# Maxima and softmax shift per block of 512 queries in a transformer kernel on one Trainium2 core

## The chip, the cores and the metric

The kernel runs on one core of one Trainium2 chip. Its time is the device time of one execution in microseconds. The core has TensorE (PE in the profile; PEld is its weight load), VectorE (DVE), ScalarE (ACT), GpSimd (POOL) and SyncE (SP), which here issues transfers. PSUM has eight banks of 512 fp32 columns.

## The reference, cut to what matters

x is 2048 tokens of 128 channels.

```python
x = x + linear_attention(layernorm(x))    # 16 heads of 8
x = x + swiglu(layernorm(x))
x = x + attention(layernorm(x))           # below
x = x + swiglu(layernorm(x))

def attention(x):   # reshaped to 16 heads of 64; b*n is 2048 in all
    q, k, v = split(x @ W_w.T + W_b)
    attn = softmax(q @ k.T * 64 ** -0.5)
    return (attn @ v) @ out_w.T + out_b
```

The reference's shapes in this case make it one sequence of 2048: every query sees every key. The weights of this attention are scaled so that scores are large; the maximum of each query's scores has to be subtracted before the exponential, and queries, keys, values and probabilities are held as a high and a low part.

## The kernel before

Everything before the attention (projections, linear attention, the first SwiGLU) and the SwiGLU behind it are the same in both kernels. The attention takes most of the time and goes in **ticks**. A tick handles one head, one block of 512 queries and two tiles of 128 keys; a head has HEAD = 32 ticks (four blocks of eight), so there are 512.

In a tick `tick(g, p, ...)`, with g the pair of heads and p the tick in it (0 to 63, shifted by ROT = 7):

- **TensorE** makes the scores (L618, L619, two tiles of keys, `scores`), and with `times_v` (L631, L633, L635) multiplies the probabilities of the tick LAG = 3 before with the values of the head. Between them it does up to three *side jobs*, `side(k)`: a score matmul for a maximum (`max`, L604), a projection to k and q of the next head (`proj`, three matmuls, L484 to L486), the transpose of the shift (`shift`, L606), the transposes of a finished output block (`turn`, L609) and its output projection (`out`, L611). The side jobs write to the three banks AUX_BANKS in turn, so TensorE can be three of them ahead of VectorE.
- **ScalarE** takes the exponential twice, in fp32 (L825) and fp16 (L829), from the 1024 score columns.
- **GpSimd** subtracts the two for the low part `p_lo` (L1195). VectorE does this in the ticks LOW_DVE = (29, 30) of a head (`low`, L1081), and in every third tick of the last head. At tick 8 GpSimd also scales and splits the weights of a coming head (`split_wkq`, L1177 to L1183).
- **VectorE** takes each side job from its bank (`take`): for a `max` it reduces 512 scores to one number per query (L1047); for a `proj` it splits the result into high and low parts (L1040, L1041). `o_divide` (L1088, L1089) divides a finished block by its sum. p32, p_hi and p_lo have four buffers (RING = 4).

A head has 64 maxima: 16 query tiles by four blocks of 512 keys. Those of the next head are made during the ticks 3 to 28 of the present one, two or three in a tick (`maxes_in`). When all 64 are there, VectorE reduces them to `row_max` and computes `neg_max` for 2048 queries (L1050, L1051), TensorE transposes it at tick SHIFT_AT = 29, VectorE adds a row of k (L1057), and SP places the row in `q2` (L399), where the score matmul adds it through a row of `k2` that holds a constant. TensorE waits for that transfer before the head's first scores. Maxima read the high part of k from `k1` and of q from `k2`, and the low part of k may overwrite part of `k1` only after them (`spread_lo`).

Ahead of the ticks a prologue projects head 0, makes its 64 maxima and its shift, and projects v for all heads: 32 products (`product`, L484 to L486, into banks 0 to 3), copied twice by ScalarE (L810, L814), with GpSimd taking the low parts (L1171). VectorE splits the weights of head 1 (L1017) and adds a bias to x (L1070) there. `ones_row(0)` (L1122, L1124) clears and fills a row of `k2` on GpSimd, between the low parts of the normalized x (L1152) and those of v; TensorE waits for it (L641).

SP's queue is in program order: `load_w`, `spread` (copies between the halves of the partitions), `spread_lo`, `place_shift`, `load_v`, `load_wo`.

## Time and profile before

| | us |
|---|---|
| median of 3 runs (lowest, highest) | 1456.04 (1453.92, 1456.43) |
| the profiled execution: its own time | 1449.83 |
| its span, first to last instruction | 1448.0 |
| busy in it: PE | 1349.1 (93%) |
| ACT | 1166.3 (81%) |
| POOL | 1134.7 (78%) |
| DVE | 1057.7 (73%) |
| mean granted clock of TensorE | 0.969 of full speed |

Busy time is a sum over the whole span; what bounds a stage is read from the stage. Durations of matmuls overlap, so the cost of one is read from the distance between starts.

### The profile page before, as it was taken

To read this page: it belongs to the slowest core of one execution; us is meant where nothing else is said; L and a number is where in the kernel's file an instruction comes from. 1 tells how busy PE (TensorE), PEld (TensorE's weight loads), DVE (VectorE), ACT (ScalarE), POOL (GpSimd) and SP (SyncE) were. 2 spreads that over 40 slices of the span, in tenths; PEclk is the share of its full clock that TensorE was granted. 3 is DMA by queue.
4 is the path that set the end of the run, shared out by engine and by line. 5 is a ranking of instruction groups with operands and counts; after the bars stand their busy time and mean duration, and the time that the engine had idled before them with its cause. 6 is when DMAs were issued, how large, how long until landed. Compare 5 with 4: busy or idle time off the path is not lost.

```text
span 1448.0 us, 37917 instructions
## 1 busy us (share of the span) xinstructions
PE 1349.1 (93%) x16382; PEld 853.6 (59%) x16382; DVE 1057.7 (73%) x1575; ACT 1166.3 (81%) x1196; POOL 1134.7 (78%) x618
## 2 busy tenths in 40 slices
PE   5799689999999999999999999999999999999988
PEld 1545345566656666666656665666566656666636
DVE  6744697787887878787778787887787878784333
ACT  1234369899898989898989898989898989899944
POOL 3314568889897979797979797979798979797745
PEclk8799899999999999999999999999999999999989
DMA  4000002010101010101010101010101010100000
GB/s 128 0 1 3 22 8 58 9 40 8 44 7 42 8 44 7 42 6 46 5 44 5 46 5 44 6 44 7 42 7 42 10 27 22 35 15 20 2 1 30
DMA packets 31336, 35.60 MB, mean 25 GB/s; under 512 B 8640, under 2 KB 22976, under 8 KB 31168
## 3 DMA queue, kind: packets, MB, share of 16 engines
q1 hardware_dynamic: 28800, 31.83, 8.1%
q8 instruction: 129, 2.11, 0.6%
q10 hardware_dynamic: 2368, 1.33, 0.3%
q14 instruction: 39, 0.32, 0.1%
HBM read 6.73 MB, written 1.05 MB: 5 GB/s over the span
## 4 chain that ended last, share of the span: by engine, by line
PE 78%; DVE 14%; POOL 4%; issue 3%; DMA 1%; ACT 1%; ACTq 0%; DVEq 0%; POOLq 0%
PE ps L604 14%; PE ps L618 13%; PE ps L619 13%; PE ps L633 8%; PE ps L635 8%; PE ps L631 8%; DVE maxes L1047 5%; POOL p_lo L1195 3%; DVE neg_max L1051 3%; PE ps L484 2%; PE ps L486 2%; PE ps L485 2%; PE ps L611 2%; PE ps L460 1%; DVE q L1041 1%
## 5 line engine op out<-in xcount | busy, mean ns | idle before, releaser
L1195 POOL TENSOR_TENSOR p_lo<-p,p_hi 128x1024 f16<-128x1024 f32 x472 | 995.1, 2136 | 155.4 <-ACT p_hi L829 146.2
L1047 DVE TENSOR_REDUCE maxes<-ps 128x1 f32<-128x512 f32 x1024 | 671.5, 689 | 120.2 <-PE ps L604 116.5
L825 ACT ACTIVATE p<-ps,exp_scale 128x1024 f32<-128x1024 f32 x512 | 576.4, 1126 | 101.7 <-PE ps L619 77.1
L829 ACT ACTIVATE p_hi<-ps,exp_scale 128x1024 f16<-128x1024 f32 x512 | 573.6, 1120 | 0.0
L631 PE MATMUL ps<-v_head,p_hi 128*128 128x65 f16 x4096 | 434.7, 194 | 3.4 <-POOL p_lo L1195 2.4
L633 PE MATMUL ps<-v_head,p_hi 128*128 128x64 f16 x4096 | 435.0, 196 | 0.0
L635 PE MATMUL ps<-v_head,p_lo 128*128 128x65 f16 x4096 | 432.7, 193 | 0.0
L631 PEld LDWEIGHTS ps<-v_head,p_hi 128*128 128x128 f16 x4096 | 383.2, 97 | 72.5 <-issue 20.2
L633 PEld LDWEIGHTS ps<-v_head,p_hi 128*128 128x128 f16 x4096 | 383.1, 98 | 56.0 <-issue 11.7
L618 PE MATMUL ps<-q,k 128*128 128x512 f16 x1024 | 392.4, 383 | 7.7 <-ACT p_hi L829 5.9
L604 PE MATMUL ps<-k 128*128 128x512 f16 x1024 | 386.3, 381 | 7.0 <-DVE maxes L1047 6.3
L619 PE MATMUL ps<-q,k 128*128 128x512 f16 x1024 | 391.7, 382 | 0.0
L635 PEld LDWEIGHTS ps<-v_head,p_lo 128*128 128x128 f16 x4096 | 383.8, 100 | 0.0
L604 PEld LDWEIGHTS ps<-k 128*128 128x128 f16 x1024 | 99.6, 98 | 109.4 <-DVE maxes L1047 15.2
L619 PEld LDWEIGHTS ps<-q,k 128*128 128x128 f16 x1024 | 100.8, 98 | 90.7 <-issue 2.5
L618 PEld LDWEIGHTS ps<-q,k 128*128 128x128 f16 x1024 | 100.6, 98 | 72.8 <-ACT p_hi L829 8.7
L1040 DVE TENSOR_SCALAR k<-ps,bkq 128x512 f16<-128x512 f32 x64 | 47.9, 748 | 52.4 <-PE ps L486 51.8
L1081 DVE TENSOR_TENSOR p_lo<-p,p_hi 128x1024 f16<-128x1024 f32 x40 | 49.3, 1248 | 49.2 <-ACT p_hi L829 47.3
L1152 POOL TENSOR_TENSOR xn_lo<-o_sb,xn_hi 128x512 fp32r<-128x512 f32 x12 | 14.9, 1276 | 66.4 <-ACT xn_hi L763 66.4
L1171 POOL TENSOR_TENSOR v_all<-p,v_all 128x512 f16<-128x512 f32 x32 | 36.9, 1167 | 20.1 <-ACT p L814 20.1
L1041 DVE SCALAR_TENSOR_TENSOR q<-ps,bkq,k 128x512 f16<-128x512 f32 x64 | 48.1, 751 | 2.3
L1063 DVE TENSOR_TENSOR xT_sb<-ps,xT_sb 128x512 f32<-128x512 f32 x32 | 22.1, 692 | 35.7 <-PE ps L611 35.7
(160 smaller groups left out, 1005.5 us busy)
## 6 DMA issues: line engine op xcount, KB each, us to landing
v_head<-v_all SPq DMA_DIRECT2D x16, 516.0 KB, 3.0
q<-k SPq DMA_DIRECT2D x64, 128.0 KB, 2.3
k<-k SPq DMA_DIRECT2D x64, 64.0 KB, 1.9
k<-q SPq DMA_DIRECT2D x64, 64.0 KB, 1.9
xT_sb<-in_xT SPq DMA_DIRECT2D x4, 256.0 KB, 6.8
wkq<-in_wkq SPq DMA_DIRECT2D x16, 64.0 KB, 2.0
out_xT<-xT_sb SPq DMA_DIRECT2D x4, 256.0 KB, 2.4
v_all<-in_wgu SPq DMA_DIRECT2D x2, 384.0 KB, 6.1
```

The costliest lines, as they stand in the source:

```text
L604: return pe.matmul(out, k1[i][:, t * P:(t + 1) * P], k2[i][:, cols(kb)], start=True, stop=True)
L618: pe.matmul(out, k1[i][:, k], q1[i][:, cols(qb)], start=True, stop=False)
L619: last = pe.matmul(out, k2[i][:, k], q2[i][:, cols(qb)], start=False, stop=True)
L631: pe.matmul(out, p_hi[:, p % RING, w], v_head[i][:, k, 0:DH + 1], start=(k == 0 and t == 0), stop=False, skip_group_check=True)
L633: pe.matmul(out[:, 0:DH], p_hi[:, p % RING, w], v_head[i][:, k, DH + 1:VW], start=False, stop=False, skip_group_check=True)
L635: last = pe.matmul(out, p_lo[:, p % RING, w], v_head[i][:, k, 0:DH + 1], start=False, stop=(k == NT - 1), skip_group_check=True)
L825: nc.scalar.activation(p32[:, p % RING, :], src, ACT.Exp, scale=exp_scale[:])
L829: nc.scalar.activation(p_hi[:, p % RING, :], src, ACT.Exp, scale=exp_scale[:]).then_inc(hi_done, 1)
L1041: nc.vector.scalar_tensor_tensor(q2[i][:, cols(b)], src, bkq[i][:], k1[i][:, cols(b)], ALU.add, ALU.subtract).then_inc(aux_used, 1)
L1047: ins = nc.vector.tensor_reduce(maxes[:, t, kb:kb + 1], src, AX, ALU.max).then_inc(aux_used, 1)
L1081: nc.vector.tensor_tensor(p_lo[:, p % RING, :], p32[:, p % RING, :], p_hi[:, p % RING, :], ALU.subtract).then_inc(lo_dve, 1)
L1195: nc.gpsimd.tensor_tensor(p_lo[:, p % RING, :], p32[:, p % RING, :], p_hi[:, p % RING, :], ALU.subtract).then_inc(lo_pool, 1)
```

## The change

- The shift is made per block of 512 queries. After each 16 maxima VectorE reduces four query tiles to `row_max` and `neg_max`, now four columns and fp16; TensorE turns them with an fp16 identity, VectorE copies four rows, SP places them for that block. Each block's first scores wait for its own shift. No row of k is added.
- Every tick from 0 to 499 has exactly two maxima, and they run MAX_AHEAD = 12 ticks ahead of the head's start plus tick: the first block of a head is done in tick 27 of the head before, the others in ticks 3, 11 and 19 of the head itself, with the shift jobs at ticks 29, 5, 13 and 21. The next head's projections stand at ticks 15 to 18.
- Maxima read q from tiles of their own (`qm`), so the low part of k goes to `k1` in one transfer without waiting for them.
- VectorE's low parts are at ticks 8 and 24; in ticks 500 to 511 every third. GpSimd's weight split stays at tick 8.
- The prologue makes 24 maxima instead of 64. Of the low parts of v GpSimd makes those of heads 0 to 7 and VectorE those of heads 8 to 15, from PSUM; ScalarE makes the fp32 copy for the former only. Head 1's weight split and the bias on x move to VectorE's ticks 1 and 3. GpSimd's fills of `k2`, the clearing of `qm` and an fp16 identity stand at the program's start.
- SP's order is written anew for this.

```diff
-PAIR = 64
+HEADS = 16
 HEAD = 32
-ROT = 7
-MAX_FROM = 3
-MAX_TO = 28
-MAXES = 64
-SIDE = 3
-SHIFT_AT = 29
+TICKS = HEADS * HEAD
+MAX_AHEAD = 12
+PROJ_AT = 15
 SPLIT_AT = 8
 H_RING = 5
 DOWN_BANK = (0, 1, 0, 3)
-LOW_DVE = (29, 30)
+LOW_DVE = (8, 24)
 KQ_LIMIT = 2.0 ** 11
 ONES = 2.0 ** 15
 AUX_BANKS = (5, 6, 7)
...
+def tick_jobs(t):
+    v, n = t % HEAD, t // HEAD
+    jobs = [("max", m // 64, m % 64) for m in range(2 * (t + MAX_AHEAD), 2 * (t + MAX_AHEAD) + 2)
+            if m // 64 < HEADS]
+    if PROJ_AT <= v < PROJ_AT + 4 and n + 1 < HEADS:
+        jobs.append(("proj", n + 1, v - PROJ_AT))
+    if v % 8 == 5 and (t + 3) // HEAD < HEADS:
+        jobs.append(("shift", (t + 3) // HEAD, (t + 3) // 8 % 4))
+    for kind, at in (("turn", 44), ("out", 46)):
+        i, rest = divmod(t - at, 8)
+        if i >= 0 and rest == 0 and i % 8 < 4 and i // 8 < HEADS // 2:
+            jobs.append((kind, i // 8, i % 8))
+    return tuple(jobs)
+FIRST_JOBS = tuple([("proj", 0, b) for b in range(4)] + [("max", 0, m) for m in range(2 * MAX_AHEAD)]
+                   + [("shift", 0, 0)])
+LAST = TICKS + 7
+JOBS = FIRST_JOBS + tuple(j for t in range(LAST) for j in tick_jobs(t))
+JOB_AT = {j: m for m, j in enumerate(JOBS)}
+def bank_of(m):
+    return 4 + m % 4 if m < len(FIRST_JOBS) else AUX_BANKS[(m - len(FIRST_JOBS)) % 3]
...
+def low_on_dve(t):
+    return t % 3 == 1 if t >= TICKS - MAX_AHEAD else t % HEAD in LOW_DVE
...
-        row_max = sb("row_max", [P, NT])
-        neg_max = sb("neg_max", [P, NT])
-        shift = sb("shift", [NT, P], F16)
+        row_max = sb("row_max", [P, 4])
+        neg_max = sb("neg_max", [P, 4], F16)
+        shift = sb("shift", [4, P], F16)
...
+            def spread(n):
+                i = n % 2
                 for b in range(NB):
                     cols = slice(b * BLK, (b + 1) * BLK)
                     sp.wait_ge(kq_split, n * NB + b + 1)
                     sp.dma_start(k2[i][DH:P, cols], k1[i][0:DH, cols]).then_inc(k2_in[b], 16)
+                    sp.dma_start(qm[i][DH:P, cols], k1[i][DH:P, cols]).then_inc(qm_in[b], 16)
                     if b % 2:
                         cols = slice((b - 1) * BLK, (b + 1) * BLK)
                         sp.dma_start(q1[i][0:DH, cols], k1[i][DH:P, cols]).then_inc(q1_in, 16)
                         sp.dma_start(q1[i][DH:P, cols], k1[i][DH:P, cols]).then_inc(q1_in, 16)
+                for b in range(NB):
+                    sp.wait_ge(qm_in[b], n * 16 + 16)
                 sp.wait_ge(q1_in, n * 64 + 64)
+                sp.dma_start(k1[i][DH:P, :], q2[i][0:DH, :]).then_inc(k_lo_in, 16)
...
+            def place_shift(n, b):
+                if b == 0:
+                    sp.wait_ge(k_lo_in, n * 16 + 16)
+                sp.wait_ge(shift_ready, 4 * n + b + 1)
+                sp.dma_start(q2[n % 2][0:1, b * BLK:(b + 1) * BLK].rearrange("o (t n) -> o t n", t=4), shift[:]
+                             ).then_inc(shift_in, 16)
+            load_w(0)
+            load_w(1)
+            spread(0)
             place_shift(0, 0)
+            sp.wait_ge(v_lo_done, NT)
+            sp.wait_ge(v_lo_dve, NT)
+            sp.wait_ge(ones_done, 5)
+            load_v(0)
             load_wo(0)
+            for n in range(HEADS):
+                if n + 1 < HEADS:
+                    if n:
+                        sp.wait_ge(pv_done, n * HEAD)
+                    load_v(n + 1)
+                place_shift(n, 1)
+                if n % 2 == 0 and n:
+                    sp.wait_ge(aux_used, JOB_AT[("out", n // 2 - 1, 3)] + 1)
+                    load_wo(n // 2)
+                if n + 2 < HEADS:
+                    load_w(n + 2)
+                place_shift(n, 2)
+                if n + 1 < HEADS:
+                    spread(n + 1)
+                place_shift(n, 3)
+                if n + 1 < HEADS:
+                    place_shift(n + 1, 0)
...
-                    return pe.matmul(out, k1[i][:, t * P:(t + 1) * P], k2[i][:, cols(kb)], start=True, stop=True)
+                    return pe.matmul(out, qm[i % 2][:, t * P:(t + 1) * P], k2[i % 2][:, cols(kb)], start=True, stop=True)
                 if kind == "shift":
-                    return pe.transpose(out[0:NT, 0:P], neg_max[:], ident)
+                    return pe.matmul(out[0:4, 0:P], neg_max[:], ident16[:], start=True, stop=True)
...
                 tile, w = slice(t * P, (t + 1) * P), slice(half * BLK, (half + 1) * BLK)
                 product(ps[:, i % 4, :], xn_hi[:, tile], xn_lo[:, tile], wv_hi[:, w], wv_lo[:, w]).then_inc(v_done, 1)
...
+                for m in first_maxes(i):
+                    side(m)
+            side(len(FIRST_JOBS) - 1)
+            def tick(t):
+                jobs = tick_jobs(t)
+                done = JOB_AT[jobs[0]] if jobs else 0
+                spare = 3 - len(jobs)
+                assert spare >= 0
+                if spare < 1:
+                    side(done)
+                if t < TICKS:
+                    if t % 8 == 0:
+                        pe.wait_ge(shift_in, (t // 8 + 1) * 16)
+                    if t < 2:
+                        pe.wait_ge(v_moved, NT)
+                        pe.wait_ge(v_lo_dve, NT)
                     else:
+                        pe.wait_ge(hi_done, t - 1)
+                    scores(t, 0)
+                if spare < 2:
+                    side(done + 1 - spare)
+                if t < TICKS:
+                    scores(t, 1)
+                if spare < 3:
+                    side(done + 2 - spare)
+                q = t - LAG
...
+                                     ps[:, i % 4, :].rearrange("p (h d) -> p h d", d=DH), ACT.Copy
+                                     ).then_inc(v_hi_done, 1)
+                if i % 2 == 0:
+                    if t >= 8:
+                        act.wait_ge(v_lo_done, t - 7)
+                    nc.scalar.activation(v32[:, t % 8, :], ps[:, i % 4, :], ACT.Copy).then_inc(v_moved, 1)
...
-                    if job[2] == 4 * NT - 1:
+                    if job[2] % 16 == 15:
+                        four = job[2] // 16
                         dve.wait_ge(aux_used, m + 1)
-                        link(nc.vector.tensor_reduce(row_max[:], maxes[:], AX, ALU.max))
+                        link(nc.vector.tensor_reduce(row_max[:], maxes[:, 4 * four:4 * four + 4, :], AX, ALU.max))
                         nc.vector.tensor_scalar(neg_max[:], row_max[:], -1.0 / ONES, shift_c[:], ALU.mult, ALU.add
                                                 ).then_inc(neg_max_ready, 1)
                 elif kind == "shift":
-                    if not (isinstance(n, int) and n < 0):
-                        dve.wait_ge(shift_in, n * 16 + 16)
-                    dve.wait_ge(k_row_in, 16 if isinstance(n, int) and n < 0 else n * 16 + 32)
-                    nc.vector.tensor_tensor(shift[:], src[0:NT, 0:P], shift[:], ALU.add).then_inc(aux_used, 1)
+                    if m >= len(FIRST_JOBS):
+                        dve.wait_ge(shift_in, (4 * n + job[2]) * 16)
+                    nc.vector.tensor_copy(shift[:], src[0:4, 0:P]).then_inc(aux_used, 1)
                     dve.wait_ge(aux_used, m + 1)
                     dve.sem_inc(shift_ready)
                 elif kind == "turn":
...
+            for i in range(2 * NT):
+                for m in first_maxes(i):
+                    take(m)
+                if i % 2:
+                    t = i // 2
+                    dve.wait_ge(v_hi_done, i + 1)
+                    nc.vector.tensor_tensor(v_all[:, 8:16, t, DH + 1:VW], ps[:, i % 4, :].rearrange("p (h d) -> p h d", d=DH),
+                                            v_all[:, 8:16, t, 0:DH], ALU.subtract).then_inc(v_lo_dve, 1)
+            take(len(FIRST_JOBS) - 1)
...
+                if t == 1:
+                    split_wkq(1, 32)
+                if t == 3:
+                    link(nc.vector.tensor_scalar(xT[:], xT[:], y_bias[:], None, ALU.add))
...
+            ones_row(0)
+            for i in range(2):
+                nc.gpsimd.memset(qm[i][0:DH, :], 0.0).then_inc(ones_done, 1)
+            pool.wait_ge(const_in, 16)
+            nc.gpsimd.tensor_copy(ident16[:], ident).then_inc(ident16_ready, 1)
...
+            for t in range(NT):
+                pool.wait_ge(v_moved, t + 1)
+                nc.gpsimd.tensor_tensor(v_all[:, 0:8, t, DH + 1:VW], v32[:, t % 8, :].rearrange("p (h d) -> p h d", d=DH),
+                                        v_all[:, 0:8, t, 0:DH], ALU.subtract).then_inc(v_lo_done, 1)
...
+                if t % HEAD == SPLIT_AT and 1 < t // HEAD + 1 < HEADS:
+                    split_wkq(t // HEAD + 1)
```

## Rows read from the trace of the kernel before

**Rows 1.** the page's part 4, the chain that ended last, by engine
```profile
PE 78%; DVE 14%; POOL 4%; issue 3%; DMA 1%; ACT 1%; ACTq 0%; DVEq 0%; POOLq 0%
```

**Rows 2.** sums by stretch: length, busy us (x instructions) of PE, PEld, DVE, ACT, POOL
```profile
512.20:1322.00 809.80, 788.92 (x10856) 510.74 (x10854) 643.09 (x978) 734.36 (x706) 707.95 (x370) 0.99 0.10 26
1322.00:1390.00 68.00, 59.91 (x963) 40.81 (x959) 19.78 (x25) 66.05 (x67) 49.68 (x24) 1.00 0.01 2
```

**Rows 3.** timeline of ScalarE, 313 to 318 us: start, duration, line
```profile
313.17 1.11 ACT L825 ACTIVATE p<-ps,exp_scale 128x1024 f32<-128x1024 f32 x1
...
315.20 1.11 ACT L825 ACTIVATE p<-ps,exp_scale 128x1024 f32<-128x1024 f32 x1
...
317.45 1.11 ACT L825 ACTIVATE p<-ps,exp_scale 128x1024 f32<-128x1024 f32 x1
```

**Rows 4.** timeline of ScalarE, first tick of all, then the last head's first two
```profile
220.51 1.12 ACT L825 ACTIVATE p<-ps,exp_scale 128x1024 f32<-128x1024 f32 x1
...
1322.11 1.13 ACT L825 ACTIVATE p<-ps,exp_scale 128x1024 f32<-128x1024 f32 x1
...
1324.10 1.15 ACT L825 ACTIVATE p<-ps,exp_scale 128x1024 f32<-128x1024 f32 x1
```

**Rows 5.** timeline of three engines, 574 to 585 us (in brackets: idle before, releaser)
```profile
574.78 6.32 POOL L1195 TENSOR_TENSOR p_lo<-p,p_hi 128x1024 f16<-128x1024 f32 x3
...
577.28 3.85 DVE L1051 TENSOR_SCALAR neg_max<-row_max,shift_c 128x16 f32<-128x16 f32 x1
...
577.10 1.11 ACT L829 ACTIVATE p_hi<-ps,exp_scale 128x1024 f16<-128x1024 f32 x1
...
584.17 1.11 ACT L825 ACTIVATE p<-ps,exp_scale 128x1024 f32<-128x1024 f32 x1 [3.96 <-PE ps L619]
```

**Rows 6.** line 1051 alone: duration ns min/median/max, first and last start
```profile
L1051 DVE TENSOR_SCALAR neg_max<-row_max,shift_c x16: 235/1627/3850, 213.6 to 1315.0; 128x16 f32<-128x16 f32 x16
```

**Rows 7.** timeline of GpSimd, 152 to 158 us
```profile
152.73 4.94 POOL L1152 TENSOR_TENSOR xn_lo<-o_sb,xn_hi 128x512 fp32r<-128x512 f32 x4 [15.92 <-ACT xn_hi L763]
```

**Rows 8.** timeline of TensorE: first projection, first v product and the second
```profile
161.37 0.76 PE L484 MATMUL ps<-xn_hi,wkq_hi 128*128 128x512 f32 x1 [10.15 <-POOL k L1124]
...
166.06 0.40 PE L484 MATMUL ps<-wv_parts,xn_hi 128*128 128x512 f32 x1
...
166.76 0.40 PE L484 MATMUL ps<-wv_parts,xn_hi 128*128 128x512 f32 x1
```

**Rows 9.** the page's part 5: busy us, mean ns of one, idle before
```profile
L1040 DVE TENSOR_SCALAR k<-ps,bkq 128x512 f16<-128x512 f32 x64 | 47.9, 748 | 52.4 <-PE ps L486 51.8
L1081 DVE TENSOR_TENSOR p_lo<-p,p_hi 128x1024 f16<-128x1024 f32 x40 | 49.3, 1248 | 49.2 <-ACT p_hi L829 47.3
```

**Rows 10.** timeline of VectorE and GpSimd, 168 to 214 us
```profile
172.65 2.11 DVE L1070 TENSOR_SCALAR xT_sb<-xT_sb,y_bias 128x2048 f32<-128x2048 f32 x1
174.79 38.49 DVE L1047 TENSOR_REDUCE maxes<-ps 128x1 f32<-128x512 f32 x64
...
168.18 8.65 POOL L1171 TENSOR_TENSOR v_all<-p,v_all 128x512 f16<-128x512 f32 x7 [5.72 <-ACT p L814]
```

**Rows 11.** the tile `shift`: its last transfer, time to issue (ns), and to landing
```profile
L399 SPq DMA_DIRECT2D q<-shift x16: 546/547/561, 214.5 to 1316.9; - x16
...
DMA to landing us min/median/max: 1.6/1.7/2.8
```

**Rows 12.** timeline of three engines, 1311 to 1317 us
```profile
1311.90 6.31 POOL L1195 TENSOR_TENSOR p_lo<-p,p_hi 128x1024 f16<-128x1024 f32 x3
...
1314.77 1.11 ACT L829 ACTIVATE p_hi<-ps,exp_scale 128x1024 f16<-128x1024 f32 x1
...
1314.96 1.18 DVE L1051 TENSOR_SCALAR neg_max<-row_max,shift_c 128x16 f32<-128x16 f32 x1
```

**Rows 13.** timeline of GpSimd, 241 to 244 us: first split operation, next low part
```profile
242.21 0.19 POOL L1177 TENSOR_TENSOR bkq<-bkq,kq_scale 128x1 f32<-128x1 f32 x1
...
243.60 2.14 POOL L1195 TENSOR_TENSOR p_lo<-p,p_hi 128x1024 f16<-128x1024 f32 x1
```

More of the change, by code:

```diff
@@ L110, in max_operands, with low_count @@
     return 4 * four + t, kb
-def low_on_dve(p, last):
-    if last and HEAD <= p:
-        return p % 3 == 1
-    return p % HEAD in LOW_DVE
+@cache
+def low_on_dve(t):
+    return t % 3 == 1 if t >= TICKS - MAX_AHEAD else t % HEAD in LOW_DVE
+@cache
+def low_count(t, dve):
+    return sum(low_on_dve(q) == dve for q in range(t + 1))
 def block_program(nc, a):
@@ L734, in _ @@
+            for t in range(LAST):
+                tick(t)
+            layernorm(3, lambda b: (aux_used, len(JOBS)))
             swiglu(1, 3)
@@ L841, in _ @@
+            act.wait_ge(v_lo_done, NT)
+            act.wait_ge(scale_ready, 1)
+            for t in range(TICKS):
+                tick(t)
             layernorm(3)
@@ L1030, in _, with take @@
             layernorm(2)
-            def take(job, bank, m, n):
+            def take(m):
+                job = JOBS[m]
                 dve.wait_ge(aux_done, m + 1)
-                src = ps[:, bank, :]
-                kind, i = job[0], job[1]
+                src = ps[:, bank_of(m), :]
+                kind, i, n = job[0], job[1] % 2, job[1]
                 if kind == "proj":
```

411 lines of the change are left out of this document (111 added, 300 removed).

## The prediction

> **What bounds the kernel now.** I read the chain of waits first, then the sums by stage, then the timeline of single ticks. The chain is 78% TensorE and 14% VectorE [rows 1]. The sums by stage show TensorE with hardly an idle moment in the middle of the attention (788.9 of 809.8 us), ScalarE and GpSimd close behind it (734 and 708 us), and in the last head, which has no maxima to make, ScalarE full instead (66.1 of 68 us) [rows 2]. So a tick lasts as long as the larger of TensorE's work and ScalarE's.
>
> The timeline gives the price of a tick. A tick with two maxima took 315.20 - 313.17 = 2.03 us, one with three 317.45 - 315.20 = 2.25 [rows 3]: a maximum costs TensorE 0.22 us, and 1.59 us are left for scores and values. A tick without maxima takes ScalarE's pace, 1324.10 - 1322.11 = 1.99 [rows 4]. GpSimd's low part takes 2.1 us a tick (6.32 us for three back to back) [rows 5]. It is slower than a tick of two maxima, and only the ticks that VectorE takes over let it catch up.
>
> The second thing to see is where the ticks stop. At 577.28 VectorE's small `neg_max`, 16 elements per partition, took 3.85 us. GpSimd ran back to back until 574.78 + 6.32 = 581.10, and `neg_max` ended at 581.13. TensorE needed it for the shift, and ScalarE then had nothing to read for 3.96 us before 584.17 [rows 5]. The same instruction alone takes 0.24 us, its median is 1.63, and 3.85 came seven times, in every other head [rows 6]. It waits for GpSimd's instruction to end.
>
> **The change, part by part.** The sum is made on the profiled execution: span 1448.0, time 1449.8 us. The median of the runs shown is 1456.0, 6.2 above it, which I add at the end.
>
> *Prologue.* Before, GpSimd cleared `k2` and filled its first row behind the low parts of `xn`; TensorE sat idle 10.15 us, released by that fill, and began its projection at 161.37 [rows 8]. These fills now stand at the program's start, where GpSimd waits for loads anyway; each 512 columns are projected as their low part arrives, the last at 152.73 + 4.94 = 157.7 [rows 7]. The clearing of the two `qm` tiles and the fp16 identity stand at the program's start too; what would uncover them is the load of the feed-forward weights coming early, and I take 0. VectorE splits four projections at two instructions of 0.75 us and some 0.1 of waiting each, 1.7 us apiece [rows 9], and being the slower of the two is done near 162.4 instead of 169.7.
> Then VectorE bound the old stage: 64 maxima took 38.49 us, 0.60 each [rows 10]. Now there are 24, and 16 low parts of v on VectorE, which I take at 0.65 each (nearest row: a maximum, also 512 elements from PSUM, 0.60 to 0.69). While the 24 maxima run, two v products cost VectorE 6 x 0.60 + 0.65 = 4.25 us. Four such pairs make 17. I let them start at 165.5, when product 6 is done, so they end at 182.5. The nine pairs after them are bound by the products and ScalarE's copies. A product takes 166.76 - 166.06 = 0.70 [rows 8], so nine pairs are 12.6 to 13.1 us: 195.6. The shift matmul, its copy (0.3 us) and a transfer (0.55 to issue and 1.7 to land [rows 11]) follow, then scores. First exponential at about 198.4, where it was 220.5 [rows 4]: **-22**. Bounds: -15 if the mixed stage runs 40% over, -26 if the v work hides all but the shift.
> Head 1's weight split and the bias on x (2.11 us [rows 10]) move from here to VectorE's ticks 1 and 3. There each of these instructions may have to wait for the end of a GpSimd instruction, as the bias add did (asked for at 172.65 while GpSimd worked through seven in 8.65 us), and those are now 2.1 us and not 1.2 long. Four such waits are 8 us, less the 1.5 ticks (3 us) of maxima that the three PSUM banks let TensorE run ahead: **+5**, once. If other gaps of GpSimd serve them, +1.
>
> *Ticks.* The number of maxima per head stays 64; 40 of the first head's go to the last head, under ScalarE's 1.99: 20 ticks at 2.03, **+1**. Per head:
> - Six ticks had no maxima. In three of them TensorE had 1.59 of work in 1.99, 0.4 idle each. These 1.2 us are now filled: 15 x -1.2 = **-18**.
> - The wait of the whole head's shift at its end goes. A block's maxima are done two ticks before its shift matmul, and that three ticks (6 us) before use. The way from there is two maxima and a copy on VectorE (about 2.4 us), then 0.55 + 1.7 on the queue: 4.7 of 6.1 us. Seven stops of 3.96 us go: **-28**.
> - The four ticks of projection now have two maxima each. TensorE needs 2.03 + 0.70 = 2.73 us, VectorE 2 x 0.60 + 1.7 = 2.9, and the division for the output stands behind the last. I add 1.1 us a head: 15 x 1.1 = **+16**. With nothing it is 0; before, three of these ticks had no maxima and did not load VectorE so.
> - SP: each block's shift stands behind other transfers. The tightest is the fourth. After the last projection come two transfers and two of `q1`, then the wait for all of them, the low part of k, and then this shift: about 9.5 us from tick 19 (1.7 of splitting, 2.2 to issue four, 2 to land, 0.6 and 0.55 to issue two, 1.7 to 2.8 to land, estimates from [rows 11]), and it is needed at tick 24, 11 us on. I take 0: the spare 1.5 us hide it, and without them it costs what is missing.
> - The four-fold `neg_max`, 64 instead of 16. TensorE does not wait for it at once. It stops only when VectorE, held, has not read the maximum whose bank it needs, which is in the tick with the shift two ticks on, some 2.5 us after the request. A wait to the end of one GpSimd instruction (1.3 to 2.1 us) hides there. I add **+4** for heads where it doesn't quite.
>
> Sum: -22 + 5 + 1 - 18 - 28 + 16 + 4 = -42: 1449.8 - 42 = 1407.8, and 6.2 for the median: **1414 us**, 2.9% faster.
>
> *The rule that speaks against it.* At 1314.96 `neg_max` was asked for while GpSimd ran three instructions from 1311.90 to 1318.21 without a break, and it was through after 1.18 us, between the second and the third [rows 12]. At 577.28 it was passed over at one such boundary and waited for the second [rows 5]. The Trainium skill, page SBUF — State Buffer, section Who interferes with whom, says that GpSimd and a VectorE instruction in a two-port mode share one pair of ports as an exclusive lock and that the second to ask blocks until the first has finished. By the Trainium skill, page VectorE: DVE Perf Modes, section What auto-detection actually checks, an even count from SBUF to SBUF qualifies whatever its type, so four elements with an fp16 result would not escape; no row here has that form. By that rule alone the wait is one instruction and the sum stays at 1414; the row of 3.85 says it can be more, and that is the first rival.
>
> **Rivals.**
> *GpSimd passes VectorE over (slower).* Passed over, VectorE comes in only when GpSimd runs dry, that is when TensorE and ScalarE have stopped: 3.96 us lost each time. What decides is how late GpSimd is. It loses 2.10 - 2.03 = 0.07 us a tick. Where `neg_max` got through, the third low part started at 1311.90 + 2 x 2.09 = 1316.08 on a result ready at 1314.77 + 1.11 = 1315.88, 0.2 us late [rows 12]; where it was passed over, at 574.78 + 2 x 2.09 = 578.96 on one ready at 578.21, 0.75 late [rows 5]. The bad place is tick 11. At tick 8 GpSimd splits weights (243.60 - 242.21 = 1.4 us [rows 13]), and at tick 9 VectorE's low part (1.25 us [rows 9]) may hold it up in turn. That leaves it 0.6 us late or more at tick 9 and 0.7 to 1.5 at tick 11, in the 14 heads that split. 14 x 4.4 (3.96 and a deeper drain) = 62: 1476 us. In half of these heads only, 31: 1445. For it: a lateness like that of the seven rows. Against: v's low parts on GpSimd ran seven in a row (168.18 + 8.65 [rows 10]), VectorE asked in their midst, and the bias add got through in 2.11 us.
> *Passed over wherever GpSimd runs back to back:* three of four blocks, 48 x 3.96 = 190: 1604. Row 1314.96 speaks against it.
> *The queue is the new wait.* If the fourth shift lands 2 us late, 16 x 2 = 32 come back: 1446.
> *The prologue gives half:* 1425, if v's low parts on VectorE cost as much as the maxima saved.
>
> **How the numbers follow.** Forecast with small misses (1396 to 1435), the half prologue among them: 0.48. Passed over at tick 11 in all 14 heads (1460 to 1495): 0.25; in half of them (1435 to 1455): 0.12. Queue late: 0.05. Passed over everywhere: 0.06. More gained than I see, under 1396: 0.04. The likeliest case's own range is 1398 to 1432. To hold 8 in 10 the range must take in the passed-over heads: 1398 to 1486. This kernel can be told from itself to about 0.2%, 3 us. Faster: 0.48 + 0.04, nearly all of the queue case (0.04) and two thirds of the half case (0.08), 0.01 of the full one: 0.65. Same: the slices of these cases next to 1456, 0.04. Slower: the rest, 0.31.
>
> **What would show it.** First exponential near 198; steps of 2.03 us in all ticks but those of projection, output and turn; heads of some 71 us where the average was (1322.11 - 220.51) / 15 = 73.4 [rows 4]; no idle time of ScalarE of 4 us. `neg_max` at most 2.2 us each. The forecast is wrong if `neg_max` shows 4 us or more at tick 11 with TensorE idle behind it, or if ticks 15 to 19 take over 3 us each.

## The result and the profile after

The changed kernel takes 1436.5 us (median of 4 runs, 1430.7 to 1439.8), the kernel before 1455.0 (1449.7 to 1456.4): ratio 0.9875, 95% interval 0.9833 to 0.9917. It is faster, by 18.5 us (1.25%) where 42 were forecast; the time lies inside the range given, 22.5 us above the 1414 forecast. The profiled execution took 1435.3 us.

The page's chain, the sums of two stretches (columns as in [rows 2]), and ScalarE's timeline through a plain pair of ticks and then the ticks of a projection:

```profile
PE 68%; DVE 24%; ACT 3%; issue 2%; DMA 1%; POOL 0%; DVEq 0%; ACTq 0%; SPq 0%
```
```profile
280.79:1309.98 1029.19, 1008.61 (x13833) 639.23 (x13832) 863.68 (x1373) 929.21 (x898) 916.17 (x477) 1.00 0.11 28
1309.98:1433.10 123.12, 110.65 (x1176) 70.80 (x1174) 65.24 (x97) 87.20 (x101) 87.37 (x48) 0.99 0.04 15
```
```profile
280.79 1.11 ACT L745 ACTIVATE p<-ps,exp_scale 128x1024 f32<-128x1024 f32 x1
...
282.82 1.11 ACT L745 ACTIVATE p<-ps,exp_scale 128x1024 f32<-128x1024 f32 x1
...
396.67 1.11 ACT L745 ACTIVATE p<-ps,exp_scale 128x1024 f32<-128x1024 f32 x1 [0.63 <-PE ps L552]
...
399.32 1.11 ACT L745 ACTIVATE p<-ps,exp_scale 128x1024 f32<-128x1024 f32 x1 [0.54 <-PE ps L552]
...
402.17 1.11 ACT L745 ACTIVATE p<-ps,exp_scale 128x1024 f32<-128x1024 f32 x1 [0.73 <-PE ps L552]
...
405.18 1.11 ACT L745 ACTIVATE p<-ps,exp_scale 128x1024 f32<-128x1024 f32 x1 [0.89 <-PE ps L552]
```

A plain tick is 2.03 us, as forecast, and no idle time of 4 us is left in the middle (ScalarE's longest between heads 1 and 14 is 1.33 us). But VectorE's share of the chain has gone from 14% [rows 1] to 24%, and the last steps around the projections (ticks 18, 19 and 20 of head 2) are 2.65, 2.85 and 3.01 us. VectorE's timeline there, and the one line `neg_max` (its columns as in [rows 6]):

```profile
397.77 0.74 DVE L955 TENSOR_SCALAR k<-ps,bkq 128x512 f16<-128x512 f32 x1
398.55 0.75 DVE L956 SCALAR_TENSOR_TENSOR q<-ps,bkq,k 128x512 f16<-128x512 f32 x1
399.44 0.18 DVE L1005 RECIPROCAL rden<-ps 128x4 f32<-128x4 f32 x1
399.66 0.42 DVE L1006 TENSOR_TENSOR o_sb<-ps,rden 128x256 f32<-128x256 f32 x1
400.00 1.28 DVE L962 TENSOR_REDUCE maxes<-ps 128x1 f32<-128x512 f32 x2
401.32 0.17 DVE L966 TENSOR_REDUCE row_max<-maxes 128x4 f32<-128x16 f32 x1
401.52 2.15 DVE L967 TENSOR_SCALAR neg_max<-row_max,shift_c 128x4 f16<-128x4 f32 x1
403.58 2.47 DVE L962 TENSOR_REDUCE maxes<-ps 128x1 f32<-128x512 f32 x4
```
```profile
L967 DVE TENSOR_SCALAR neg_max<-row_max,shift_c x64: 230/1428/2153, 180.0 to 1351.5; 128x4 f16<-128x4 f32 x64
```

VectorE has no idle moment: four projections (the last is shown), the division, the block's maximum and `neg_max` follow each other, and at the end four maxima have piled up behind `neg_max`; TensorE has three banks for such jobs. `neg_max` takes at most 2.15 us; the wait of 3.85 [rows 6] is gone.

Who TensorE waited for, over the whole execution (us, times, longest), before the experiments:

```profile
PEld ps L537 <- DVE maxes L962: 35.0, 62, 3.9
PEld ps L539 <- issue: 27.5, 64, 0.8
...
PEld ps L564 <- DVE o_sb L1006: 19.8, 23, 1.4
```

Three suspects, each of which gets its own experiment: VectorE late with a maximum (line 537), a gap without a named cause ahead of each shift's weight load (line 539), and VectorE late with a block's division (line 564).

Where the 14.9 us of span went, stretch by stretch. The stretches are cut at the last layer norm's output (line 871, now 785) and at first exponentials:

| stretch | before | after | difference | forecast |
|---|---|---|---|---|
| start to the layer norm's output | 151.30 | 154.72 | +3.4 | 0 |
| from there to the first exponential | 69.21 | 51.03 | -18.2 | -22 |
| head 0 | 72.18 | 75.04 | +2.9 | +1 |
| heads 1 to 14 | 1029.42 | 1029.19 | -0.2 | -22 |
| last head and the rest | 125.85 | 123.12 | -2.7 | +1 |

The forecast's shares: heads 1 to 14 have six of the seven stops (-24), and fourteen fifteenths of the filled ticks (-17), the projections (+15) and the waits of `neg_max` (+4). The differences in the first and last stretch can't be told from the spread between executions: in the traces below the first ranges from 151.2 to 156.6 (151.3 and 156.1 in two of the kernel before, with the same code in it) and the last from 121.5 to 126.0. Heads 1 to 14 agree between traces to 0.1 us wherever their code is the same (0.3 for e7 and e9), so they are the measure in what follows.

### The profile page after: what moved, and what is told of

Same layout as the page of the kernel before. It is cut to its first block, busy times and chain, and to the rows that moved or that the text cites. A ratio compares the mean times of both kernels' runs of the same rounds, so it can differ in the third digit from the quotient of the medians.

```text
span 1433.1 us, 38465 instructions
## 1 busy us (share of the span) xinstructions
PE 1349.8 (94%) x16430; PEld 842.4 (59%) x16430; DVE 1114.1 (78%) x1730; ACT 1153.7 (81%) x1180; POOL 1146.1 (80%) x610
## 3 DMA queue, kind: packets, MB, share of 16 engines
q10 hardware_dynamic: 2368, 1.33, 0.3%
## 4 chain that ended last, share of the span: by engine, by line
PE 68%; DVE 24%; ACT 3%; issue 2%; DMA 1%; POOL 0%; DVEq 0%; ACTq 0%; SPq 0%
PE ps L537 12%; PE ps L551 12%; PE ps L552 12%; DVE maxes L962 9%; PE ps L564 7%; PE ps L566 7%; PE ps L568 6%; DVE q L956 3%; DVE neg_max L967 3%; DVE k L955 3%; PE ps L544 2%; PE ps L417 2%; PE ps L419 2%; PE ps L418 1%; PE ps L393 1%
## 5 line engine op out<-in xcount | busy, mean ns | idle before, releaser
L1104 POOL TENSOR_TENSOR p_lo<-p,p_hi 128x1024 f16<-128x1024 f32 x477 | 1006.6, 2134 | 138.7 <-ACT p_hi L748 136.0
L748 ACT ACTIVATE p_hi<-ps,exp_scale 128x1024 f16<-128x1024 f32 x512 | 567.1, 1108 | 0.0
L564 PE MATMUL ps<-v_head,p_hi 128*128 128x65 f16 x4096 | 430.7, 193 | 11.9 <-DVE o_sb L1006 10.6
L537 PE MATMUL ps<-k,qm 128*128 128x512 f16 x1024 | 388.2, 380 | 18.8 <-DVE maxes L962 18.5
L537 PEld LDWEIGHTS ps<-k,qm 128*128 128x128 f16 x1024 | 99.8, 98 | 131.8 <-DVE maxes L962 35.0
L967 DVE TENSOR_SCALAR neg_max<-row_max,shift_c 128x4 f16<-128x4 f32 x64 | 101.3, 1584 | 2.3
L1069 POOL TENSOR_TENSOR xn_lo<-o_sb,xn_hi 128x512 fp32r<-128x512 f32 x12 | 14.9, 1277 | 62.5 <-ACT xn_hi L684 62.5
L998 DVE TENSOR_TENSOR p_lo<-p,p_hi 128x1024 f16<-128x1024 f32 x35 | 44.0, 1258 | 9.7 <-ACT p_hi L748 9.7
L827 DVE TENSOR_TENSOR v_all<-ps,v_all 128x512 f32<-128x512 f32 x24 | 16.6, 690 | 41.5 <-ACT v_all L693 41.2
```

Of the source, the lines that this page charges most:

```text
L537: return pe.matmul(out, qm[i % 2][:, t * P:(t + 1) * P], k2[i % 2][:, cols(kb)], start=True, stop=True)
L564: pe.matmul(out, p_hi[:, p % RING, w], v_head[i][:, k, 0:DH + 1], start=(k == 0 and t == 0), stop=False, skip_group_check=True)
L748: nc.scalar.activation(p_hi[:, t % RING, :], src, ACT.Exp, scale=exp_scale[:]).then_inc(hi_done, 1)
L967: nc.vector.tensor_scalar(neg_max[:], row_max[:], -1.0 / ONES, shift_c[:], ALU.mult, ALU.add).then_inc(neg_max_ready, 1)
L1104: nc.gpsimd.tensor_tensor(p_lo[:, t % RING, :], p32[:, t % RING, :], p_hi[:, t % RING, :], ALU.subtract).then_inc(lo_pool, 1)
```

## The experiments

Times are medians; the interval is that of the ratio to the kernel before, run beside each. The other three columns are read from the one trace of each run, as above.

| run | time us | ratio, 95% | heads 1 to 14 | first exponential after the layer norm | head 0 |
|---|---|---|---|---|---|
| changed kernel | 1436.5 | 0.9833 to 0.9917 | 1029.2 | 51.0 | 75.0 |
| e1_cols | 1422.4 | 0.9764 to 0.9797 | 1013.4 | 51.2 | 75.8 |
| e3_apart | 1424.4 | 0.9760 to 0.9808 | 1017.1 | 51.0 | 76.3 |
| e4_cols_apart | 1422.4 | 0.9773 to 0.9810 | 1017.1 | 51.2 | 73.1 |
| e6_before_division | 1404.3 | 0.9640 to 0.9689 | 1000.0 | 51.2 | 71.9 |
| e10_single_again | 1408.2 | 0.9665 to 0.9706 | 1000.0 | 50.9 | 75.0 |
| e5_pad | 1411.9 | 0.9683 to 0.9733 | 1002.2 | 51.8 | 75.1 |
| e7_pad_division | 1391.7 | 0.9562 to 0.9602 | 988.8 | 52.0 | 74.2 |
| e8_vlow_gpsimd | 1414.7 | 0.9717 to 0.9758 | 1013.4 | 48.8 | 70.7 |
| e12_split_early | 1411.4 | 0.9688 to 0.9730 | 1013.4 | 48.6 | 69.2 |
| e9_all | 1386.1 | 0.9506 to 0.9552 | 989.1 | 49.9 | 67.5 |
| e2_before_cols | 1433.6 | 0.9845 to 0.9880 | 1011.1 | 72.7 | 69.1 |
| e11_before_fills | 1444.0 | 0.9915 to 0.9949 | 1029.3 | 61.6 | 70.9 |

**1. `neg_max` without the wait, in the changed kernel.** Theory A is that VectorE is full in ticks 15 to 21 and so pays for the wait; theory B that the projections' work sets the stretch; theory C that the shift jobs are the loss.
```diff
-nc.vector.tensor_scalar(neg_max[:], row_max[:], -1.0 / ONES, shift_c[:], ALU.mult, ALU.add
-                        ).then_inc(neg_max_ready, 1)
+for c in range(4):
+    last = nc.vector.tensor_scalar(neg_max[:, c:c + 1], row_max[:, c:c + 1], -1.0 / ONES,
+                                   shift_c[:], ALU.mult, ALU.add)
+last.then_inc(neg_max_ready, 1)
```


> The changed kernel with neg_max written by four instructions of 128x1 in place of one of 128x4. In the changed kernel's trace the one instruction takes 1.58 us in the mean over 64, and 2.15 us at tick 19, between two of the ticks with a projection; in the kernel before a 128x1 instruction beside GpSimd's work took 0.21 us. Theory A (in ticks 15 to 21 VectorE is full, so that this wait is paid in time there): the four together take under 0.5 us, the stretch from tick 15 to 21 gets 1.5 to 2 us shorter in each of 15 heads, and the kernel takes 1405 to 1414 us, 22 to 30 under the 1436.5 of the changed kernel. Theory B (the projections' own work on VectorE sets that stretch, the wait lies beside TensorE's work): under 5 us are gained, 1432 or more. Theory C (the shift jobs on TensorE are the loss): nothing is gained, 1435 to 1438.

1422.4: between A and B. Each of the 256 instructions took 0.21 us, four in a row 0.58. Heads 1 to 14 fell by 15.8 us, 1.1 a head: the wait is paid for in time, but for only half of what A said. Tick by tick, 12.2 of the 15.8 us are in tick 20, behind the wait of 2.15 us, and 3.6 in tick 12, behind one of 1.7 us; behind the waits of 1.2 to 1.4 us at ticks 3 and 27 the steps are the same in both traces.

**2. The same in the kernel before,** with sixteen columns.
```diff
-nc.vector.tensor_scalar(neg_max[:], row_max[:], -1.0 / ONES, shift_c[:], ALU.mult, ALU.add
-                        ).then_inc(neg_max_ready, 1)
+for c in range(NT):
+    last = nc.vector.tensor_scalar(neg_max[:, c:c + 1], row_max[:, c:c + 1], -1.0 / ONES,
+                                   shift_c[:], ALU.mult, ALU.add)
+last.then_inc(neg_max_ready, 1)
```

> The kernel before with neg_max written by sixteen instructions of 128x1 in place of one of 128x16, nothing else. If the stop of 3.96 us in seven of the heads is the wait of that one instruction for the port that it shares with GpSimd, the sixteen take 1 to 1.5 us together, the stops go, and the time falls by 7 times 2.5 to 3.5 us, 17 to 25, to 1430 to 1438. If the stop comes from the length of the chain from the last maximum to the shift's transfer, whoever waits in it, it falls by under 10 us.

1433.6, in the range expected if the wait is that of the one instruction: the stop of 3.96 us [rows 5] comes from it. The sixteen take 2.03 us, more than the 1 to 1.5 expected. What is left of the stop is 1.06:
```profile
434.31 2.03 DVE L1052 TENSOR_SCALAR neg_max<-row_max,shift_c 128x1 f32<-128x1 f32 x16
...
438.31 1.11 ACT L825 ACTIVATE p<-ps,exp_scale 128x1024 f32<-128x1024 f32 x1 [1.06 <-PE ps L619]
```
This edit of three lines gives the kernel before as much as the whole change did (20.3 us against 18.5).

**3. The projections apart, alone and with single columns.**
```diff
-PROJ_AT = 15
+PROJ_AT = (10, 15, 17, 18)
-    if PROJ_AT <= v < PROJ_AT + 4 and n + 1 < HEADS:
-        jobs.append(("proj", n + 1, v - PROJ_AT))
+    if v in PROJ_AT and n + 1 < HEADS:
+        jobs.append(("proj", n + 1, PROJ_AT.index(v)))
-SPLIT_AT = 8
+SPLIT_AT = 6
-LOW_DVE = (8, 24)
+LOW_DVE = (6, 24)
```


> The changed kernel with the four projections of a head at ticks 10, 15, 17 and 18 in place of 15 to 18, and, so that the weights are split by then, the split and the low part of VectorE beside it at tick 6 in place of 8. neg_max is the one instruction of 128x4. Theory A: VectorE has one projection less between tick 15 and 20 and a tick to recover at 16, so the wait of 2.15 us at tick 19 finds it less behind: 0.8 to 1.5 us a head, 1414 to 1424. Theory B: the bunching is all of the loss, 1.5 to 2.4 us a head, 1400 to 1414. Theory C: 1434 to 1438.

> Both edits: neg_max in four instructions of 128x1 and the projections at ticks 10, 15, 17 and 18. Theory A: a little under the first of the two alone, 1400 to 1410, since the wait was most of it. Theory B: as the projections apart alone, within 4 us. Theory C: 1433 to 1438. If the gains of the two add, 2.4 us a head in all: 1400.

1424.4 and 1422.4, heads 1 to 14 equal (1017.1). In these heads moving the projections alone is worth 12.1 us, removing the wait alone 15.8, and both together 12.1, so less than the single columns by themselves. e3 is at the upper edge of what A expects, e4 where B does and well above A's 1400 to 1410: neither theory alone. That the single columns add nothing here is no proof that the wait is hidden, for in e3 most of the wait is gone: at ticks 11 and 19 of these heads `neg_max` found GpSimd idle or nearly done and took 0.23 to 0.36 us.
```profile
L967 DVE TENSOR_SCALAR neg_max<-row_max,shift_c x64: 229/787/1459, 181.7 to 1342.3; 128x4 f16<-128x4 f32 x64
```
And the next wait took over; it is in e3's list:
```profile
PEld ps L564 <- DVE o_sb L1006: 29.3, 31, 1.4
PEld ps L539 <- issue: 27.1, 64, 0.4
```
It rose from 19.8 us in 23 waits to 29.3 in 31. A finished block is divided at ticks 3, 11, 19 and 27, and the next block's values can't start before it. With projections at ticks 10 and 18, VectorE comes to the division late twice a head.

**4. A plain tick ahead of every division.** On top of the single columns:
```diff
-PROJ_AT = 15
+PROJ_AT = (9, 15, 16, 17)
-SPLIT_AT = 8
+SPLIT_AT = 5
-LOW_DVE = (8, 24)
+LOW_DVE = (5, 24)
```


> On top of the single-column neg_max (1422.4 us): the projections at ticks 9, 15, 16 and 17, the weight split and the low part of VectorE at tick 5. With the projections at 10, 15, 17 and 18, the ticks 10 and 18 stand just ahead of the division of a finished block (ticks 11 and 19), and the trace has TensorE's values waiting for that division 0.9 us at each, twice a head; the gain of not bunching them was lost there. Here one plain tick lies between a projection and every division. If the wait for the division is what keeps the heads at 72.4 to 72.6 us, 0.7 to 1 us a head comes back: 1408 to 1414, and the waits of the values for the division fall below 10 us in all. If the order of the projections does nothing, 1420 to 1424.

1404.3, below what was expected; against e1 heads 1 to 14 fell by another 13.4 us, and the wait for the division fell from 20.0 us to
```profile
PEld ps L564 <- DVE o_sb L1008: 5.9, 16, 1.4
```

**5. With that order, the one wide `neg_max` again.**

> The kernel with the projections at ticks 9, 15, 16 and 17 (1404.3 us), but with neg_max as the one instruction of 128x4 again. Its wait for GpSimd comes at ticks 3, 11, 19 and 27, each now one plain tick behind the last projection. If the wait costs only where VectorE is full, it is hidden now: within 3 us, 1402 to 1408. If it is paid wherever it falls, as the 14 us of the single-column run might be read, 10 to 15 us come back: 1414 to 1419.

1408.2, at the edge of the expected range, and heads 1 to 14 take 999.97 us in both traces. So in this order the wait costs nothing in these heads. The medians are 3.9 us apart; the two traces differ in head 0 (75.0 against 71.9) and in the first and last stretch, which vary from one execution to the next. The waits are shorter here too, at most 1.44 us, and 0.95 at tick 19 where it was 2.15:
```profile
L967 DVE TENSOR_SCALAR neg_max<-row_max,shift_c x64: 229/1211/1440, 179.9 to 1322.1; 128x4 f16<-128x4 f32 x64
```
Whether a wait of 2.15 us would hide in this order too is not shown: waits of 0.95 to 1.44 do. In the changed kernel, then, the wait and the crowded projections cost 29.2 us together in 14 heads (1029.2 - 1000.0), and the new order recovers all of it by itself. It gives VectorE a plain tick and shortens the wait at once, and no run separates the two. (The order moves the weight split and VectorE's low part from tick 8 to 5 too; these were not moved by themselves.) Where the loss sits, as the mean step from a tick's first exponential to the next tick's, heads 1 to 14, in the ticks in which the traces differ:

| tick | 8 | 9 | 12 | 17 | 18 | 19 | 20 |
|---|---|---|---|---|---|---|---|
| changed kernel | 2.03 | 2.03 | 2.61 | 2.74 | 2.66 | 2.96 | 3.22 |
| e1_cols | 2.03 | 2.03 | 2.36 | 2.74 | 2.66 | 2.96 | 2.36 |
| e10_single_again | 2.24 | 2.53 | 2.36 | 2.53 | 2.03 | 2.14 | 2.36 |

**6. The shift's matmul at full width.** On top of the single columns:
```diff
-neg_max = sb("neg_max", [P, 4], F16)
+neg_max = sb("neg_max", [P, P], F16)
...
+nc.gpsimd.memset(neg_max[:, 4:P], 0.0).then_inc(ident16_ready, 1)
...
-return pe.matmul(out[0:4, 0:P], neg_max[:], ident16[:], start=True, stop=True)
+return pe.matmul(out[:, 0:P], neg_max[:], ident16[:], start=True, stop=True)
```


> On top of the single-column neg_max (1422.4 us): the shift's matmul gets 128 columns of weights in place of 4 (columns 4 to 127 of neg_max are cleared once at the start), so that it has the shape of all its neighbours. In both traces so far each of the 64 shift jobs has 0.42 us before its weight load in which TensorE waits for nothing that the profile shows, and a tick pair with a shift job is 0.25 us longer than two plain ones. If the narrow shape is what costs (the array's tile changes), the gap goes and 60 times 0.15 to 0.25 us come back: 1407 to 1414. If the job itself costs (one more weight load and matmul, and the count of 4 changes nothing), the time stays within 2 us of 1422 and the gap stays.

1411.9, heads 1 to 14 11.2 us less, 0.20 for each of their 56 shift jobs. TensorE's loads around one such job, first in the changed kernel, then with the full width (from the run of part 7):
```profile
383.48 0.10 PEld L552 LDWEIGHTS ps<-q,k 128*128 128x128 f16 x1
384.00 0.08 PEld L539 LDWEIGHTS ps<-ident,neg_max 128*4 128x4 f16 x1 [0.42 <-issue]
384.15 0.10 PEld L564 LDWEIGHTS ps<-v_head,p_hi 128*128 128x128 f16 x1
```
```profile
381.43 0.10 PEld L552 LDWEIGHTS ps<-q,k 128*128 128x128 f16 x1
381.65 0.10 PEld L539 LDWEIGHTS ps<-ident,neg_max 128*128 128x128 f16 x1
381.86 0.10 PEld L564 LDWEIGHTS ps<-v_head,p_hi 128*128 128x128 f16 x1
```
The wide load starts 0.22 us after the one ahead of it, while the score matmul still runs, as the loads around it do; the narrow one starts 0.52 after, within 0.07 us of that matmul's end. The Trainium skill, page TensorE: Matmul & The Clock Gate, section Weight-path perf modes — Fast Weight Load (FWL) and DoubleRow, makes the fast load depend on there being 128 weights of a type other than FP32. That sets the same two cases apart as these runs, but the loads themselves take 80 and 98 ns here, so it is not their own duration that differs; why the narrow one isn't pulled ahead stays open.

**7. The edits of parts 1, 4 and 6 together.**

> All three edits: neg_max in single columns, projections at 9, 15, 16 and 17, and the shift's matmul of 128 columns. If both gains are there and add, 1395 to 1404. If the narrow matmul costs nothing, as the run with the projections moved, within 3 us.

1391.7, a little below what was expected; heads 1 to 14 988.8, which is 11.2 less than e6: the savings add fully.

**8. The low parts of v all on GpSimd again** (ScalarE copies all 32 products to `v32`, GpSimd makes 32 low parts, VectorE none), on top of the single columns.
```diff
-                if i % 2 == 0:
-                    if t >= 8:
-                        act.wait_ge(v_lo_done, t - 7)
-                    nc.scalar.activation(v32[:, t % 8, :], ps[:, i % 4, :], ACT.Copy).then_inc(v_moved, 1)
+                if i >= 8:
+                    act.wait_ge(v_lo_done, i - 7)
+                nc.scalar.activation(v32[:, i % 8, :], ps[:, i % 4, :], ACT.Copy).then_inc(v_moved, 1)
...
-                if i % 2:
-                    t = i // 2
-                    dve.wait_ge(v_hi_done, i + 1)
-                    nc.vector.tensor_tensor(v_all[:, 8:16, t, DH + 1:VW], ps[:, i % 4, :].rearrange("p (h d) -> p h d", d=DH),
-                                            v_all[:, 8:16, t, 0:DH], ALU.subtract).then_inc(v_lo_dve, 1)
...
-            for t in range(NT):
+            for i in range(2 * NT):
...
```

> Undoes one part of the prologue, on top of the single-column neg_max (1422.4 us): all 32 low parts of v on GpSimd again, behind 32 copies of ScalarE. My sum had the prologue at 22 us in one piece; the changed kernel's trace gives 18. GpSimd's low part takes 1.13 us and ScalarE's two copies 1.32, so the 16 pairs would take GpSimd 36 us, against 30 from the last projection to the end of the v products in the changed kernel. Expected: the first exponential 7 to 10 us later and 1429 to 1433. If the fewer maxima and the earlier fills were the whole gain, under 3 us: 1422 to 1425.

1414.7, a miss on the other side: 8 us faster than the single columns alone (1422.4), not 9 slower. From the layer norm to the shift's matmul behind the last v product it takes as long as in the changed kernel (42.3 us against 42.4). What is saved lies behind: VectorE's last low part no longer stands ahead of the shift's copy, and the early ticks are undisturbed. In the changed kernel (start us, us; SPq is the queue):
```profile
198.48 0.69 DVE L989 TENSOR_TENSOR v_all<-ps,v_all 128x512 f16<-128x512 f32 x1 [0.82 <-ACT v_all L731]
199.09 0.27 DVE L972 CAST shift<-ps 4x128 f16<-4x128 f32 x1
199.50 0.74 SPq L346 DMA_DIRECT2D q<-shift  x1
...
202.04 0.61 PE L551 MATMUL ps<-q,k 128*128 128x512 f16 x1 [4.69 <-DMA q<-shift]
```
This chain, then the first matmuls of scores and maxima at a clock that fell while TensorE stood idle for 4.69 us (granted 0.72 in 200 to 206, and 0.50, the lower level of 1.2 GHz, in 202 to 204; a 512-column matmul takes 0.63 us there against 0.38), and 1.28 us of table load for the exponential are what my 22 us had left out. From the shift's matmul (197.13) to the first exponential (205.75) it took 8.6 us where my sum had 2.8; that the forecast missed by only 4 us is luck, since the matmul itself came 1.9 us earlier after the layer norm than summed.

**9. Head 1's weight split.** In e1's head 0 the fourth tick took 7.39 us: three of the four instructions of the split each waited for a whole GpSimd instruction (GpSimd ran four in a row from 207.99, 8.42 us; the shortest times of the three instructions in the kernel before are 0.28, 0.23 and 0.29 us).
```profile
208.06 2.15 DVE L935 TENSOR_SCALAR wkq<-wkq,kq_scale 128x128 f32<-128x128 f32 x1
...
210.24 2.04 DVE L937 CAST wkq_hi<-wkq 128x128 fp32r<-128x128 f32 x1
...
212.32 2.11 DVE L938 TENSOR_TENSOR wkq_lo<-wkq,wkq_hi 128x128 fp32r<-128x128 f32 x1
214.35 2.47 DVE L962 TENSOR_REDUCE maxes<-ps 128x1 f32<-128x512 f32 x4
215.09 0.61 PE L537 MATMUL ps<-k,qm 128*128 128x512 f16 x1 [3.85 <-DVE maxes L962]
```
How many of them wait differs between the traces (head 0: 70.7 to 76.3 with the split at tick 1), which may be some of the spread of the medians. On top of part 8:
```diff
+            split_wkq(1, 32)
+            link(nc.vector.tensor_scalar(xT[:], xT[:], y_bias[:], None, ALU.add))
             take(len(FIRST_JOBS) - 1)
...
-                if t == 1:
-                    split_wkq(1, 32)
-                if t == 3:
-                    link(nc.vector.tensor_scalar(xT[:], xT[:], y_bias[:], None, ALU.add))
```


> On top of the run with all low parts of v on GpSimd (1414.7 us, whose head 0 took 70.7 us in the profiled execution, against 75.8 and 75.0 where VectorE had half of them): the split of head 1's weights and the bias on x ahead of the first shift's copy, in VectorE's 13.9 idle us. If those instructions were what made the early ticks long, head 0 keeps at most 70.5 and the time is 1412 to 1415; the wait of 7.39 us at the fourth tick can't come in any execution. If it is slower by over 3 us, the split stands in the way of the first shift.

1411.4; head 0 takes 69.2 us and its first ten ticks 1.99 to 2.01 each. The moved part costs nothing where it stands now: the first exponential is not later (48.6).

**10. One part of the change alone in the kernel before:** the fills of the first `k2` at the program's start (the two `k2` tiles get space of their own for it, not shown).
```diff
             ones_row(1)
+            ones_row(0)
...
             xn_low(2)
-            ones_row(0)
```


> The kernel before with one part of the change alone: the clearing and the first row of the first k2 at the program's start (and the two k2 tiles out of the space that the feed-forward parts used). My sum let the projections' splitting end at 162.4 in place of 169.7. Expected if that gap is passed on to the end of the 64 maxima, which VectorE does without a pause: 6 to 7.5 us less, 1446.5 to 1448 against 1454. If only TensorE's last start counts (161.37 in place of 157.7), 3 to 4 us: 1450 to 1451. If the clearing is in the way of the weights' conversion at the start, 0 or a loss.

1444.0, more than expected; the first exponential comes 7.6 us sooner after the layer norm (69.2 to 61.6), close to the 7.3 between my 169.7 and 162.4. These are single traces: e2's prologue, in which only `neg_max` differs (2.03 us for 0.23), is 3.4 us longer than that of the kernel before, so 1.6 us of it is no effect of an edit. Of the prologue's 18.2 us some 7.6 are the fills, and 10.6, by difference alone, the 40 fewer maxima with the sharing of v; the sharing by itself is no gain, since undoing it in part 8 brought the first exponential 2.4 us forward.

**11. All of it in one kernel** (parts 7, 8 and 9), with the table of Exp loaded ahead.
```diff
             act.wait_ge(scale_ready, 1)
+            load_table(ACT.Exp)
             for t in range(TICKS):
```

> On top of the version with three edits (1391.7 us): the low parts of v all on GpSimd, the split of head 1's weights and the bias on x placed where VectorE then idles (13.9 us ahead of the first shift's copy in the trace with the low parts on GpSimd) instead of ticks 1 and 3, and the table of Exp loaded ahead of the first scores. In that version head 0 takes 74.2 us, its fourth tick 7.39 and its fifth 3.06 us, because three of the split's instructions wait about 2.1 us each for a GpSimd instruction. If the head's surplus is that wait, head 0 falls to 69.5 to 70.5 us (4 to 4.7 less); the first exponential comes 2.4 + 1.2 us earlier against the last layer norm of x: 8 in all, 1381 to 1385. If head 0's surplus is something else (the first load of v), 1386 to 1390.

1386.1, one us above the range expected if head 0's surplus was the split's wait, and 4.7% under the kernel before. Head 0 did fall, further than expected (67.5); what is missing is in the prologue. The table load gave nothing (49.9 us to the first exponential where e12 has 48.6 without it): it is over at 201.54, but ScalarE also waits for GpSimd's last low part of v, and goes on at 204.42:
```profile
198.95 5.43 POOL L1080 TENSOR_TENSOR v_all<-p,v_all 128x512 f16<-128x512 f32 x5
...
200.26 1.28 ACT L668 ACT_TABLE_LOAD   x1
...
204.42 0.20 ACT L668 ACTIVATE idle<-eps 128x1 f32<-128x1 f32 x1 [2.87 <-POOL v_all L1080]
204.53 1.10 ACT L742 ACTIVATE p<-ps,exp_scale 128x1024 f32<-128x1024 f32 x1
```
That wait is the next bound of the prologue.

## Why the prediction was off

**What held.** The prologue (-18.2 for -22, with the luck told in part 8; the fills 7.6 for 7.3). The plain tick of 2.03 us. The seven stops: gone, and shown to be the one instruction. The queue: with the projections at 15 to 18 no scores past the first tick waited for a shift's transfer, 4.8 us in one wait being all that the transfers cost. And the rival that would have made it slower fell: `neg_max` was never passed over, although GpSimd was 0.67 to 0.80 us late at tick 11 of heads 1 to 14, as late as in [rows 5]. Head 1's tick 11, from the timelines of GpSimd, ScalarE and VectorE:
```profile
302.11 6.32 POOL L1104 TENSOR_TENSOR p_lo<-p,p_hi 128x1024 f16<-128x1024 f32 x3
304.40 1.11 ACT L748 ACTIVATE p_hi<-ps,exp_scale 128x1024 f16<-128x1024 f32 x1
304.64 1.72 DVE L967 TENSOR_SCALAR neg_max<-row_max,shift_c 128x4 f16<-128x4 f32 x1
```
The third low part started at about 302.11 + 2 x 2.11 = 306.33 on a result ready at 304.40 + 1.11 = 305.51, 0.8 us late, and `neg_max` was through at 306.36, between the second and the third. The Trainium skill, page SBUF — State Buffer, section Who interferes with whom, says that the second to ask waits for the first to finish. The traces agree: all 64 stayed within one GpSimd instruction (2.15 us at most). The row of 3.85 spoke for more, and I had given it 0.25, 0.12 and 0.06; the rule of the page was right here. Neither of my signs of being wrong came: no `neg_max` of 4 us, and ticks 15 to 19 at 2.66 to 2.96 us in the mean; the loss was largest in tick 20, at 3.22.

**What failed: "I add +4" for the four-fold `neg_max`, because "a wait to the end of one GpSimd instruction hides there".** I priced it against a VectorE that was otherwise free to catch up, and apart from the projections ("I add 1.1 us a head: 15 x 1.1 = +16"). At ticks 3 and 27 it does hide. At tick 19 it doesn't: VectorE's work in a tick of projection takes 2.88 us in the trace against TensorE's 2.74, so it enters tick 19 already late, and there stand, one behind the other, the division, the block's maximum, `neg_max` with its wait of 2.15, and then the maxima whose banks TensorE needs. At tick 11, with a wait of 1.7 us and no projection near, it hides only in part. Taken out of the changed kernel first, the wait is worth 15.8 us in heads 1 to 14 (e1; 12.2 in tick 20, 3.6 in tick 12), where the sum had 3.7. The crowding that is left then is worth 13.4 (e1 to e6), where the sum had 14.9 for it. The size of the +16 was therefore about right, though the two can't be priced apart: the new order alone removes all 29.2 us (changed kernel against e10), 10.5 more than the 18.7 of the sum.

**What was left out: the shift job.** I counted its 64 copies and transfers on VectorE and the queue, and nothing on TensorE. It costs 0.20 us each beyond a wide one: 11.2 us in heads 1 to 14. Together 10.5 + 11.2 = 21.7, which is the difference between -22 and -0.2 to within 0.3 us. With both faults taken out, 1029.4 - 24 - 16.8 = 988.6 was the forecast for these heads, and e7 has 988.8. The sum closes, but of its two remaining terms only the stops were tested by themselves (six in these heads: e2 has 18.3 us less with 6 x 1.06 of them left); the 16.8 of the filled ticks follow by difference.

**Small ones.** The prologue lacked 4 us (part 8). The +5 for head 1's split is a matter of luck: against 69.2 with the split moved ahead, head 0 takes 70.7 in one trace and 75.8 in another with the same order of ticks. The 3.4 us of the first stretch are within what executions of the kernel before differ by.

## What to carry to other kernels

Before pricing added work in a tick as the excess of one engine over another, list all that this engine must do in the ticks around it, and where its backlog is next drained: a wait that is hidden where the engine has slack (1.4 us at tick 3, at no cost) is paid where it has a backlog (2.15 us at tick 19, 0.87 us a head). Space heavy jobs so that a plain tick stands ahead of each job with a deadline (here the division). Where a tiny instruction on VectorE waits for one on GpSimd, look for a form that doesn't (single columns here); where a matmul's weights are narrow, try them padded to their neighbours' width.

## What the runs showed of the hardware

- A VectorE instruction of 128x4 from SBUF to SBUF (f32 to f16, `neg_max`) waited for the GpSimd instruction in progress in 63 of 64 cases (up to 2.15 us), and took 0.23 us in the one in which GpSimd was idle; the same work as 128x1 instructions took 0.21 us each, whatever GpSimd did, 256 of 256 in e1.
- A weight load of 4 columns between loads of 128 started 0.52 us after the load ahead of it, at the end of the matmul then running, in place of 0.22: 0.20 us lost each, although the load itself is shorter (80 against 98 ns). Padded to 128 columns the gap is gone (e5, e7).
- The wait of 3.85 us of the 128x16 instruction in the kernel before [rows 5], longer than one GpSimd instruction, was not reproduced by any 128x4 instruction at the same lateness of GpSimd (0.67 to 0.80 us against 0.75). What made VectorE wait for a second one there stays open.
